# Graph attention on one core: the last group's remainders on GpSimd, seven slots ahead of the last projection

## Chip, cores, metric

One core of one Trainium2 chip. The metric is the device time of one execution in microseconds (us). Before the change the median of three runs is 274.92 us (274.70 to 274.93).

## The reference

One graph attention layer behind a layer norm, with 4096 nodes and 128 features:

```python
h = jnp.maximum(_layernorm(x, axis=-1), 0.0)
Wh = h @ W
s1, s2 = Wh @ a1, Wh @ a2
e = leaky_relu(s1[:, None] + s2[None, :], negative_slope=0.2)
att = softmax(where(adj > 0, e, -9e15), axis=1)
out = x + elu(att @ Wh)
```

`adj` is a 4096 by 4096 int32 matrix, 64 MB, and is read once.

## The kernel before

The exponential of a leaky ReLU of `s1 + s2` is one of two products, `exp(s1)·exp(s2)` or the same with slope 0.2, and the sign of `s1 + s2` says which. So attention is two sums of matmuls: one over the edges of one sign (bank A), one over the edges of the other (bank B), each of 0/1 masks in fp8 times the rows of `Wh` scaled by their factor `exp(s2)` or `exp(0.2·s2)`.

The nodes stand in 32 slots of 128, in 8 groups `g` of 4 slots. The output goes by 8 groups `w` of 4 tiles `b`; each tile is summed in two halves `hf` of 16 slots, so a group has 8 halves `r`. Each slot of a half is one matmul into A (`sum_a`) and one into B (`sum_b`). An operand row is `Y[:, s, a, :]` in fp16: the high part of a product (columns 0 to C, C = 129), and beside it the remainder, product minus high part.

**Preparation** runs group by group through all engines:
- TensorE: `turn_x(w)` transposes (L1099, L1100), `project(w)` multiplies by the weights (L1129), `sum_rows(g)` adds up the plain rows of group `g` for a mean that a node without neighbours would get (L1109).
- ScalarE: `store_hT` (L918), `factors(g)` (L935, exponentials of `s12`), `high(g)` (L940, high part into `Y`), and between them signs into `T_mem` (L923).
- VectorE: `read_s12` (L479), `scale_rows` (L489 and L493), and between them `code_edges` (L458, edges of half a tile as a byte), `mask_b` (L466, edges AND signs) and `mask_a` (L470, XOR with them), and some signs (`first_signs`, L506).
- GpSimd: the remainders of groups 0 to 6, four instructions each (L406), after `high(g)`. The remainder of group 7 is one VectorE instruction of all four slots (L609).

**The first group** has an order of its own: halves (0,0), (1,0), (0,1), (1,1), then the others. TensorE does the 32 matmuls of half 0 and the 32 of half 1, and then the first 8 slots of halves 2 and 3 (32 matmuls, the quarters), for which `quarter_masks` (L525, L527) makes masks of 8 slots of both tiles at once. Then come the other slots of halves 2 and 3, whose masks are made by `masks_behind_quarters` (L533, L536) and which need all of `Y`. Half 0 is awaited by `wait_for_half(0, 0)` just ahead of `group(0, ...)`: it wants the masks (`at_ready`), the `Y` of 16 slots, and the stored rows.

Each engine works through its own instructions in the order written, and engines meet by semaphores. `prod` is a ring of three groups. `LATE = 2`: the rows of the last two groups aren't summed by `sum_rows` but from `Y` in the first group's course: `sum_late_rows` (L1118, behind half 5), a copy of its result to `rowsum` by VectorE (L802), and two small matmuls that add and spread it (L1232, behind half 6).

**From group 1 on** a loop runs over `w`. TensorE does 256 matmuls a group, VectorE makes the masks of the halves to come, ScalarE the signs of the next group and the scaling of bank B (L997), GpSimd stores results (L424). SyncE loads `adj`.

Of the kernel before, what the change touches and what calls it, by code (L numbers as in the profile page):

```python
# [6 lines left out]
def build(nc, x, adj, adjT, W, a1, a2, out):  # L7
# [52 lines left out]

    ROWS = 2

    LATE = 2
    MAX_F16 = 65472.0

    DVE_SIGNS = (4, 2)
# [6 lines left out]
    with ctx:  # L73
# [34 lines left out]
        scale = early[:, 3 * D:4 * D].bitcast(i32)  # L108
        wa_prod = early[:, 4 * D:6 * D].rearrange("p (a d) -> p a d", a=2)
        a_row = early[0:1, 6 * D:8 * D]  # L110
        scratch = sb("scratch", [P, HR * GC + 3 * C], f32)
        h_sb = scratch[:, 0:HR * GC].rearrange("p (r s d) -> p r s d", r=HR, s=B)
        eneg = scratch[:, 0:GC].rearrange("p (s d) -> p s d", s=B)
        res = scratch[:, GC:2 * GC].rearrange("p (s d) -> p s d", s=B)
# [13 lines left out]
        invf = sb("invf", [P, G, B], f32)  # L128

        inv16 = sb("inv16", [P, LATE * B, 2], f16)  # L130
        rowsum = scratch[0:2, 2 * GC + C:2 * GC + 3 * C]
        meanS = sb("meanS", [P, C], f32)
        s12 = sb("s12", [P, S, 2], f32)
        shift = sb("shift", [P, 3], f32)
# [170 lines left out]
        def y_half(g, lo):  # L305

            return Y[:, slots(g), :, lo * C:(lo + 1) * C]
# [55 lines left out]
        @block.gpsimd  # L363
        def _(pool):
            pool.memset(ones[:, :], 1.0).then_inc(consts_set, 1)
            pool.memset(minushalf[:, :], -0.5).then_inc(consts_set, 1)
            pool.memset(meanS[:, D:C], 1.0).then_inc(consts_set, 1)
            pool.memset(mv[:, :, 2], EPS).then_inc(consts_set, 1)
            pool.memset(mv[:, :, 3], -1.0).then_inc(consts_set, 1)
            pool.memset(ident[:, :], 0.0).then_inc(consts_set, 1)  # L370
            pool.wait_ge(consts_set, 6)
            pool.affine_select(out=ident[:, :], in_=ident[:, :], compare_op=ALU.not_equal, fill=1.0,
                               base=0, pattern=[[-1, P]], channel_multiplier=1).then_inc(ident_ready, 1)

            def invert_std(w):
                pool.wait_ge(mv_done, (w + 1) * B)
                pool.tensor_tensor(rstd[:, slots(w)], mv[:, slots(w), 1], mv[:, slots(w), 2],
                                   ALU.add).then_inc(veps_ready, 1)
                pool.wait_ge(veps_ready, w + 1)
                pool.tensor_tensor(rstd[:, slots(w)], rstd[:, slots(w)], minushalf[:, slots(w)],  # L380
                                   ALU.pow).then_inc(rstd_ready, 1)

            pool.memset(negident[:, :], 0.0).then_inc(negident_step, 1)
            pool.wait_ge(negident_step, 1)
            pool.affine_select(out=negident[:, :], in_=negident[:, :], compare_op=ALU.not_equal, fill=-1.0,
                               base=0, pattern=[[-1, P]], channel_multiplier=1).then_inc(negident_step, 1)

            def shift_rows(w):
                pool.wait_ge(rstd_ready, w + 1)
                pool.tensor_tensor(offset[:, slots(w)], rstd[:, slots(w)], mv[:, slots(w), 3],  # L390
                                   ALU.mult).then_inc(minus_ready, 1)
                pool.wait_ge(minus_ready, w)
                pool.tensor_tensor(offset[:, slots(w)], offset[:, slots(w)], mv[:, slots(w), 0],
                                   ALU.mult).then_inc(offset_ready, 1)

            invert_std(0)
            invert_std(1)
            shift_rows(1)
            for w in range(2, AHEAD):
                invert_std(w)  # L400
            for g in range(G - 1):


                pool.wait_ge(high_ready, g + 1)
                for b in range(B):
                    pool.tensor_tensor(Y[:, g * B + b, :, C:2 * C], prod[:, g % RING, b], Y[:, g * B + b, :, 0:C],  # L406
                                       ALU.subtract).then_inc(y_ready, 1)
                if g + AHEAD < G:
                    invert_std(g + AHEAD)


            pool.wait_ge(s1T_ready, 1)
            pool.dma_start(s1_dram[:, :], s1T[:, :]).then_inc(s1_written, 16)
            pool.wait_ge(s1_written, 16)
            pool.dma_start(s1row[:, ROWS * GC:N],
                           s1_dram.rearrange("s p -> (s p)").partition_broadcast(P)).then_inc(rows_loaded, 16)

            pool.wait_ge(flag_ready, 1)
            usual = pool.value_load(flag[0:1, 0:1], min_val=0, max_val=1)
            with pool.If(usual > 0):  # L420
                pool.sem_inc(res_free, 1)
                with pool.Fori(0, G - 1) as w:
                    pool.wait_ge(res_ready, w + 1)
                    pool.dma_start(out_v[w], res.rearrange("p s d -> p (s d)")).then_inc(out_stored, 16)  # L424
                    pool.wait_ge(out_stored, w * 16 + 16)
                    pool.sem_inc(res_free, 1)
            with pool.Else():
                pool.wait_ge(y_ready, S - B)
                pool.wait_ge(rows_loaded, 16)
                pool.sem_inc(g_enter, 1)  # L430

        @block.vector
        def _(dve):
# [139 lines left out]
            for g in range(G):  # L573
                scale_rows(g)
                dve.reciprocal(invf[:, g, :], prod[:, g % RING, :, 0, D]).then_inc(inv_ready, 1)

                if g in (1, 2, 3):
                    code_edges(0, g - 1)
                if g == 4:
                    negate_s2(3)  # L580
                    first_signs(3, 1, 0, 0, DVE_SIGNS[0] // 2)
                if g == 5:
                    dve.wait_ge(dve_signs, DVE_SIGNS[0])
                    masks(0, 0)
                if g == 6:
                    masks(0, 1)
                if g + 1 < G:
                    read_s12(g + 1)

                if g == 0:  # L590
                    row_stats(3)
                    for a, extreme in enumerate((ALU.min, ALU.max)):
                        dve.tensor_reduce(exp_lim[:, a:a + 1], expo.bitcast(f32), AX.X, extreme).then_inc(lim_ready, 1)
                    for a in range(2):
                        dve.tensor_scalar(e_bias[:, a:a + 1], shift[:, 0:1], (1.0 - ALPHA, ALPHA - 1.0)[a], None,
                                          ALU.mult).then_inc(e_step, 1)
                if g == 4:
                    first_signs(3, 1, 0, DVE_SIGNS[0] // 2, DVE_SIGNS[0])
                if 1 <= g <= G - 4:
                    row_moments(g + 3)  # L600
                    row_stats(g + 3)
                if g == 7:
                    code_edges(0, 3)
                    quarter_masks()
            negate_s2(7)
            first_signs(7, 2, 0, B - DVE_SIGNS[1])
            dve.wait_ge(high_ready, G)
            dve.wait_ge(y_ready, S - B)
            dve.tensor_tensor(y_half(G - 1, 1), prod[:, (G - 1) % RING], y_half(G - 1, 0),  # L609
                              ALU.subtract).then_inc(y_ready, B)  # L610
            masks_behind_quarters()

            dve.wait_ge(s12_ready, G)
# [185 lines left out]
            masks(0, 6)  # L799
            choose_path()  # L800
            dve.wait_ge(late_summed, 1)
            dve.tensor_copy(rowsum[:, :], p_late).then_inc(rowsum_ready, 1)  # L802
            code_edges(0, 7)
            masks(0, 7)
            add_sums(0, RT)
# [262 lines left out]
        def _(pe):  # L1068
# [110 lines left out]
            project(1)  # L1179
            pe.wait_ge(negident_step, 2)  # L1180

            SUMMED = {3: (0,), 4: (1,), 5: (2,), 6: (3, 4), 7: (5,)}
            for w in range(ROWS, G):
                turn_x(w)
                if w == ROWS:
                    spread_s1(0)
                for g in SUMMED.get(w, ()):
                    sum_rows(g)
                project(w)
                if w == ROWS + 2:  # L1190
                    spread_s1(1)

            def group(w, first, last):
                for r in range(GH):
                    b, hf = part(w, r)
                    for j in range(HS // 2 if first and r in (2, 3) else 0, HS):
                        s = hf * HS + j
                        if not (last and r == GH - 1):
                            sum_a(r, b, s)

                        t = sum_b(r, b, s, first and b == 0)
# [24 lines left out]
                    if first and r == R + 1:  # L1226
                        sum_late_rows()
                    if first and r == R + 2:
                        pe.wait_ge(rowsum_ready, 1)
                        pe.wait_ge(mmB_ready, 1)  # L1230
                        for k in range(2):
                            t = nc.tensor.matmul(PX[:, 0:D], ones[0:2, :], rowsum[:, k * C:k * C + D], start=k == 0,  # L1232
                                                 stop=k == 1)
                        t.then_inc(last_mean_summed, 1)
                    if not ((first or last) and r + 1 == GH):
                        wait_for_half(w + (r + 1) // GH, (r + 1) % GH)

            wait_for_half(0, 0)
            group(0, True, False)
            pe.wait_ge(flag_ready, 1)  # L1240
            usual = pe.value_load(flag[0:1, 0:1], min_val=0, max_val=1)
# [83 lines left out]
```

## Time and profile before

| | us |
|---|---|
| median of the runs | 274.92 |
| the profiled execution | 274.6 |
| its span | 272.9 |
| TensorE busy | 263.6 |
| VectorE busy | 243.8 |
| ScalarE busy | 194.2 |
| GpSimd busy | 43.3 |

The rows below are from the profiled execution. Times are counted from the start of its span. PE is TensorE, PEld its weight load, DVE VectorE, ACT ScalarE, POOL GpSimd. A row of a timeline gives start, duration, engine, line, instruction, output and input, the count, and in brackets the idle time just before it with what ended it. Consecutive instructions of one form are merged into one row. Durations of instructions in a row overlap, since each engine is a pipeline: the next one starts before the one before it has ended.

### The profile page before, as it was taken

The numbers are of one execution on the slowest core, as the hardware profiler recorded it, in microseconds if no ns is written. First come the engines' busy times: TensorE is split into PE (matmuls) and PEld (weight loads), VectorE is DVE, ScalarE is ACT, GpSimd is POOL, SyncE is SP. The second block draws the span as 40 slices with busy tenths as digits, with TensorE's granted clock in tenths as the row PEclk, the third lists the DMA queues.
The fourth block names the chain that finished last, engine by engine and source line by source line (L and its number), as shares of the span: only waits on it lengthen the run. The fifth ranks groups of instructions, "written<-read, shape, count | busy, mean of one in ns | idle before, by whom it ended". The sixth has DMA issues, their size and how long they took to land.

```text
span 272.9 us, 6638 instructions
## 1 busy us (share of the span) xinstructions
PE 263.6 (97%) x2309; PEld 233.2 (85%) x2309; DVE 243.8 (89%) x493; ACT 194.2 (71%) x338; POOL 43.3 (16%) x68
## 2 busy tenths in 40 slices
PE   6999989999999999999999999999999999999992
PEld 5888988888888888888888888888888888888881
DVE  4899989998999989997999789978997899889984
ACT  2589999999999877787778777877787778001001
POOL 4389894110000100010001000100001000100000
PEclk9999999999999999999999999999999999999998
DMA  7999802579999897888697888898788869200100
GB/s 239 420 432 435 334 2 77 233 288 412 375 372 359 320 364 283 319 339 305 271 329 309 322 307 307 307 341 312 262 331 319 317 243 336 114 2 0 40 20 25
DMA packets 7525, 73.18 MB, mean 268 GB/s; under 512 B 902, under 2 KB 1556, under 8 KB 3028
## 3 DMA queue, kind: packets, MB, share of 16 engines
q1 hardware_dynamic: 6624, 69.47, 67.3%
q0 software_dynamic: 736, 3.42, 3.3%
q8 instruction: 10, 0.16, 0.2%
q10 hardware_dynamic: 148, 0.07, 0.1%
q14 instruction: 7, 0.06, 0.1%
HBM read 70.85 MB, written 2.11 MB: 267 GB/s over the span
## 4 chain that ended last, share of the span: by engine, by line
PE 78%; DVE 11%; issue 4%; ACT 3%; DMA 3%; ACTq 0%; DVEq 0%; POOLq 0%
PE PA L1145 18%; PE TP L1145 18%; PE PR L1149 18%; PE PB L1149 18%; DVE V L458 2%; DMA out<-scratch 2%; DVE BT L466 1%; ACT T_mem L923 1%; DMA BT<-in_a 1%; DVE V L470 1%; PE PT L1129 1%; DVE T_mem L506 1%; ACT WhM L935 1%; PE PJ L1072 1%; DVE fr L489 1%
## 5 line engine op out<-in xcount | busy, mean ns | idle before, releaser
L923 ACT ACTIVATE T_mem<-s1row,s (+1 forms) x250 | 157.5, 709 | 1.3 <-issue 0.9
L1145 PE MATMUL PA<-Y,V 128*128 128x258 f16 x512 | 113.7, 273 | 0.2 <-DVE V L527 0.2
L1149 PE MATMUL PB<-Y,BT 128*128 128x258 f16 x512 | 113.6, 273 | 0.0
L1149 PE MATMUL PR<-Y,BT 128*128 128x258 f16 x512 | 112.0, 273 | 0.2 <-DVE V L470 0.2
L1145 PE MATMUL TP<-Y,V 128*128 128x258 f16 x512 | 112.1, 273 | 0.0
L458 DVE TENSOR_SCALAR V<-adj_sb 128x2048 uint8<-128x2048 int32 x64 | 79.3, 1239 | 12.3 <-PE PR L1149 8.5
L1145 PEld LDWEIGHTS PA<-Y,V 128*128 128x128 fp8e4 x512 | 50.1, 98 | 6.9 <-DVE V L527 0.5
L1145 PEld LDWEIGHTS TP<-Y,V 128*128 128x128 fp8e4 x512 | 50.1, 98 | 6.6 <-issue 0.2
L1149 PEld LDWEIGHTS PR<-Y,BT 128*128 128x128 fp8e4 x512 | 50.0, 98 | 6.6 <-issue 0.4
L1149 PEld LDWEIGHTS PB<-Y,BT 128*128 128x128 fp8e4 x512 | 50.1, 98 | 6.2
L470 DVE TENSOR_TENSOR V<-V,BT 128x512 int32<-128x512 int32 x62 | 43.2, 696 | 0.3
L466 DVE TENSOR_TENSOR BT<-V,T_mem 128x512 int32<-128x512 int32 x62 | 42.8, 690 | 0.2
L424 POOL DMA_DIRECT2D out<-scratch x7 | 7.6, 1092 | 191.0 <-DVE scratch L672 191.0
L997 ACT ACTIVATE WhM<-PR,E 128x258 f32<-128x258 f32 x16 | 7.6, 473 | 22.0 <-PE PR L1149 21.9
L997 ACT ACTIVATE WhM<-PB,E 128x258 f32<-128x258 f32 x16 | 7.6, 473 | 21.8 <-PE PB L1149 21.8
L406 POOL TENSOR_TENSOR Y<-WhM,Y 128x258 f16<-128x258 f32 x28 | 22.4, 833 | 0.0
L1006 ACT ACTIVATE scratch<-scratch 128x128 f32<-128x128 f32 x4 | 1.2, 309 | 15.7 <-DVE scratch L694 13.1
L437 DVE BATCH_NORM_STATS2 stats<-x_sb 128x6 f32<-128x128 f32 x32 | 6.9, 276 | 3.8 <-DMA x_sb<-in_x 3.8
L1100 PE MATMUL TP<-negident,mv 128*128 128x128 f32 x48 | 9.3, 275 | 0.0
L1099 PE MATMUL TP<-ident,x_sb 128*128 128x128 f32 x48 | 9.3, 275 | 0.0
L940 ACT ACTIVATE Y<-WhM 128x1032 f16<-128x1032 f32 x8 | 8.5, 1064 | 0.8 <-DVE WhM L493 0.8
L380 POOL TENSOR_TENSOR rstd<-rstd,minushalf 128x4 f32<-128x4 f32 x8 | 8.9, 1118 | 0.6
(134 smaller groups left out, 187.0 us busy)
## 6 DMA issues: line engine op xcount, KB each, us to landing
adj_sb<-in_adjT SPq DMA_DIRECT2D x30, 2048.0 KB, 7.7
adj_sb<-in_adjT SPq DMA_DIRECT2D x4, 1024.0 KB, 9.9
x_sb<-in_x SPq DMA_DIRECT2D x8, 256.0 KB, 4.3
out<-scratch POOLq DMA_DIRECT2D x7, 256.0 KB, 3.2
s1row<-s_rows POOLq DMA_DIRECT2D x1, 1536.0 KB, 10.8
out<-scratch SPq DMA_DIRECT2D x4, 64.0 KB, 1.6
BT<-in_W ACTq DMA_DIRECT2D x1, 64.0 KB, 3.1
BT<-in_a ACTq DMA_DIRECT2D x2, 0.5 KB
```

The source lines that it names most:

```text
L380: pool.tensor_tensor(rstd[:, slots(w)], rstd[:, slots(w)], minushalf[:, slots(w)], ALU.pow).then_inc(rstd_ready, 1)
L406: pool.tensor_tensor(Y[:, g * B + b, :, C:2 * C], prod[:, g % RING, b], Y[:, g * B + b, :, 0:C], ALU.subtract).then_inc(y_ready, 1)
L458: dve.tensor_scalar(V[:, r % R, :], adj_sb[:, b, hf * HC:(hf + 1) * HC], 0.0, float(EDGE), ALU.is_gt, ALU.mult).then_inc(v_ready, 1)
L466: dve.tensor_tensor(half_words(BT, r), half_words(V, r), signs, ALU.bitwise_and).then_inc(bt_ready, 1)
L470: dve.tensor_tensor(half_words(V, r), half_words(V, r), half_words(BT, r), ALU.bitwise_xor).then_inc(at_ready, 1)
L923: act.activation(T8[:, (w + 1) % 2, s, :], s1row[:, bass.ds(w * GC, GC)], ACT.Sign, bias=s12[:, s, 1:2]).then_inc(signs_ready, count)
L940: act.activation(y_half(g, 0), prod[:, g % RING], ACT.Copy).then_inc(high_ready, 1)
L997: act.activation(partB[:, b, :], PB[b % 2][:, 0:2 * C], ACT.Copy, scale=E[:, 1, bass.ds(w * B + b, 1)]).then_inc(partB_ready, 1)
L1099: nc.tensor.matmul(TP[:, b * P:(b + 1) * P], x_sb[:, s, :], ident[:, :], start=True, stop=False)
L1100: t = nc.tensor.matmul(TP[:, b * P:(b + 1) * P], mv[:, s, 0:1].to_broadcast([P, P]), negident[:, :], start=False, stop=True)
L1145: return nc.tensor.matmul(PA[b % 2][:, 0:2 * C], fp8_slot(V, r, s % HS), Y[:, s, 0, 0:2 * C], start=s == 0, stop=s == S - 1)
L1149: return nc.tensor.matmul(PB[b % 2][:, 0:2 * C], fp8_slot(BT, r, s % HS), Y[:, s, 1, 0:2 * C], start=s == 0 and not beside, stop=s == S - 1)
```

## The change

Group 7's remainders go to GpSimd, slot by slot, like those of the other groups; VectorE's single instruction and its waits go. In the preparation VectorE reads `s12` of the next group between `mask_b` and `mask_a` of halves 0 and 1, instead of behind both. TensorE awaits half 0 ahead of `project(7)` and does its first seven slots there (14 matmuls). `sum_rows(5)` goes (`LATE` is 3), so `sum_late_rows` has 12 matmuls instead of 8. VectorE adds the two parts of its result in two instructions, and one small matmul spreads it instead of two. `scratch` is one column smaller.

```diff
-    LATE = 2
+    EARLY = 7
+    LATE = 3
...
-        scratch = sb("scratch", [P, HR * GC + 3 * C], f32)
+        scratch = sb("scratch", [P, HR * GC + C + D], f32)
...
-        rowsum = scratch[0:2, 2 * GC + C:2 * GC + 3 * C]
+        rowsum = scratch[0:2, 2 * GC + C:2 * GC + C + D]
...
-            for g in range(G - 1):
+            for g in range(G):
                 pool.wait_ge(high_ready, g + 1)
...
-                pool.wait_ge(y_ready, S - B)
+                pool.wait_ge(y_ready, S)
...
                 if g == 5:
                     dve.wait_ge(dve_signs, DVE_SIGNS[0])
-                    masks(0, 0)
-                if g == 6:
-                    masks(0, 1)
+                if g in (5, 6):
+                    mask_b(0, g - 5)
                 if g + 1 < G:
                     read_s12(g + 1)
+                if g in (5, 6):
+                    mask_a(0, g - 5)
...
             first_signs(7, 2, 0, B - DVE_SIGNS[1])
-            dve.wait_ge(high_ready, G)
-            dve.wait_ge(y_ready, S - B)
-            dve.tensor_tensor(y_half(G - 1, 1), prod[:, (G - 1) % RING], y_half(G - 1, 0),
-                              ALU.subtract).then_inc(y_ready, B)
             masks_behind_quarters()
...
-            dve.tensor_copy(rowsum[:, :], p_late).then_inc(rowsum_ready, 1)
+            dve.tensor_copy(rowsum[:, :], p_late[:, 0:D]).then_inc(rowsum_ready, 1)
+            dve.wait_ge(rowsum_ready, 1)
+            dve.tensor_tensor(rowsum[:, :], p_late[:, C:C + D], rowsum[:, :], ALU.add).then_inc(rowsum_ready, 1)
...
-            SUMMED = {3: (0,), 4: (1,), 5: (2,), 6: (3, 4), 7: (5,)}
+            SUMMED = {3: (0,), 4: (1,), 5: (2,), 6: (3, 4)}
...
                 for g in SUMMED.get(w, ()):
                     sum_rows(g)
+                if w == G - 1:
+                    wait_for_half(0, 0)
+                    for s in range(EARLY):
+                        sum_a(0, 0, s)
+                        sum_b(0, 0, s, True)
                 project(w)
...
-                    for j in range(HS // 2 if first and r in (2, 3) else 0, HS):
+                    begun = (EARLY, 0, HS // 2, HS // 2)[r] if first and r < R else 0
+                    for j in range(begun, HS):
...
-                        pe.wait_ge(rowsum_ready, 1)
+                        pe.wait_ge(rowsum_ready, 2)
                         pe.wait_ge(mmB_ready, 1)
-                        for k in range(2):
-                            t = nc.tensor.matmul(PX[:, 0:D], ones[0:2, :], rowsum[:, k * C:k * C + D], start=k == 0,
-                                                 stop=k == 1)
-                        t.then_inc(last_mean_summed, 1)
+                        nc.tensor.matmul(PX[:, 0:D], ones[0:2, :], rowsum[:, :], start=True,
+                                         stop=True).then_inc(last_mean_summed, 1)
...
-            wait_for_half(0, 0)
             group(0, True, False)
```

## Rows read from the trace of the kernel before

**Rows 1.** The page, part 1: busy us of each engine.

```profile
PE 263.6 (97%) x2309; PEld 233.2 (85%) x2309; DVE 243.8 (89%) x493; ACT 194.2 (71%) x338; POOL 43.3 (16%) x68
```

**Rows 2.** Waits, whole span: us in total, times, longest.

```profile
DVE V L458 <- PE PR L1149: 8.5, 11, 1.2
```

**Rows 3.** Timeline of TensorE, 36 to 50 us.

```profile
36.09 1.06 PE L1109 MATMUL PB<-WhM,invf 128*128 128x128 f32 x8
37.87 1.16 PE L1129 MATMUL PJ<-Wext,T_mem 128*128 128x130 f32 x8 [0.72 <-ACT T_mem L918]
...
46.30 0.28 PE L1145 MATMUL PA<-Y,V 128*128 128x258 f16 x1 [0.23 <-DVE V L527]
...
49.90 0.27 PE L1145 MATMUL PA<-Y,V 128*128 128x258 f16 x1
```

**Rows 4.** Timeline of VectorE, 34 to 50 us, and one row at 64.57.

```profile
34.38 0.66 DVE L466 TENSOR_TENSOR BT<-V,T_mem 128x512 int32<-128x512 int32 x1
35.08 1.05 DVE L470 TENSOR_TENSOR V<-V,BT 128x512 int32<-128x512 int32 x1
...
38.55 1.10 DVE L466 TENSOR_TENSOR BT<-V,T_mem 128x512 int32<-128x512 int32 x1
...
41.37 0.53 DVE L489 TENSOR_TENSOR fr<-WhM,rstd 128x8 f32<-128x8 f32 x1 [0.56 <-ACT WhM L935]
41.93 1.23 DVE L493 TENSOR_TENSOR WhM<-PJ,fr 128x1024 f32<-128x1024 f32 x1
...
43.15 1.64 DVE L458 TENSOR_SCALAR V<-adj_sb 128x2048 uint8<-128x2048 int32 x1
44.83 0.69 DVE L525 TENSOR_TENSOR BT<-V,T_mem 128x512 int32<-128x512 int32 x1
45.55 0.69 DVE L527 TENSOR_TENSOR V<-V,BT 128x512 int32<-128x512 int32 x1
...
46.35 0.88 DVE L506 TENSOR_SCALAR T_mem<-s1row,stats 128x512 int8<-128x512 f32 x2
47.15 1.23 DVE L609 TENSOR_TENSOR Y<-WhM,Y 128x1032 f16<-128x1032 f32 x1
...
49.06 0.69 DVE L536 TENSOR_TENSOR V<-V,BT 128x512 int32<-128x512 int32 x1
...
64.57 0.69 DVE L470 TENSOR_TENSOR V<-V,BT 128x512 int32<-128x512 int32 x1
```

**Rows 5.** Timeline of GpSimd in narrow stretches, single remainders (L406).

```profile
21.10 1.62 POOL L406 TENSOR_TENSOR Y<-WhM,Y 128x258 f16<-128x258 f32 x1
...
34.41 1.18 POOL L406 TENSOR_TENSOR Y<-WhM,Y 128x258 f16<-128x258 f32 x1
...
36.59 0.68 POOL L406 TENSOR_TENSOR Y<-WhM,Y 128x258 f16<-128x258 f32 x1
...
39.06 1.12 POOL L406 TENSOR_TENSOR Y<-WhM,Y 128x258 f16<-128x258 f32 x1
...
43.07 0.64 POOL L406 TENSOR_TENSOR Y<-WhM,Y 128x258 f16<-128x258 f32 x1
```

**Rows 6.** Timeline of ScalarE, 35 to 45 us.

```profile
35.39 0.70 ACT L923 ACTIVATE T_mem<-s1row,s 128x512 int8<-128x512 f32 x1
36.24 0.49 ACT L935 ACTIVATE WhM<-s,shift 128x4 f32<-128x4 f32 x2
...
37.25 0.58 ACT L918 ACTIVATE T_mem<-TP 128x512 f32<-128x512 f32 x1
...
43.69 1.06 ACT L940 ACTIVATE Y<-WhM 128x1032 f16<-128x1032 f32 x1
```

**Rows 7.** The chain that ended last, pieces of TensorE: start, us, what.

```profile
61.26 0.97 PE PJ L1118 x8
...
65.85 0.64 PE PT L1232 x4
```

**Rows 8.** Stretch 267.7 to 270.2: length, TensorE busy, granted clock, DMA share, GB/s.

```profile
267.70:270.20 2.50, 0.00 (x0) 1.00 0.12 33
```

## The prediction

> **What bounds the kernel now.** I read the page's busy shares first [rows 1]: TensorE is busy 97% of the span, VectorE 89%. Such a share says that a second saved on TensorE counts nearly everywhere, but not that it counts in the stage that is edited, so the waits come next [rows 2]. The longest wait between the two is VectorE's for TensorE, 8.5 us in 11 waits at L458, nearly all in the loop; TensorE has none there. So whatever TensorE gains or loses up to the loop reaches the end whole. Third I read TensorE's timeline where the change lies [rows 3]: `sum_rows(5)` at 36.09, a hole of 0.72 us (it waits for ScalarE's copy L918), `project(7)` at 37.87, then `group(0)`; a stop of 0.23 us for the quarter masks at 46.30; the next halves at 49.90. From 46.30 to 49.90 are 32 matmuls, 0.11 us each and 0.07 over.
>
> Two rows carry the judgement. TensorE resumes at 46.30, 0.06 us behind the end of L527 (45.55 + 0.69 = 46.24) [rows 3, 4]: the start of the quarters is **set by VectorE**. So the matmuls that the change does earlier count only if VectorE makes the quarter masks earlier too. Therefore the fourth view is VectorE's timeline [rows 4], and since GpSimd gets new work beside it, GpSimd's one by one [rows 5].
>
> **How VectorE and GpSimd stand to each other.** In rows 4 the same mask takes 0.66 to 0.69 us (34.38, 44.83, 45.55, 49.06), but 1.05 and 1.10 (35.08, 38.55) while GpSimd makes remainders. GpSimd's remainder takes 0.68 at 36.59 and 0.64 at 43.07, but 1.18, 1.12 and 1.62 at 34.41, 39.06 and 21.10 [rows 5]. The starts fit together: the mask issued at 38.55 ends at 39.65, that is 0.59 behind the start of the remainder at 39.06; the coding of an edge tile (L458) issued at 43.15 ends at 44.79, 1.08 behind the end of GpSimd's last remainder (43.07 + 0.64 = 43.71). I read this as **taking turns**: each waits until the other's running instruction is through. The prices: a remainder alone holds 0.60 to 0.64 us; with a mask in between the next one comes 1.05 to 1.09 later, with an L458 1.59 later (21.10 + 1.62, less the overlap of 0.03). A mask ends 0.59 behind its turn, L458 1.08 behind, the small product L489 0.07 behind. The scaling L493, which reads PSUM, takes 1.23 beside GpSimd too and takes no turn (41.93).
>
> The Trainium skill (SBUF — State Buffer, "Who interferes with whom") says that VectorE and GpSimd share one pair of ports under an exclusive lock, which is held for the whole instruction, and that a VectorE operation with two SBUF inputs contends with GpSimd's reads. The trace agrees on the turns, but a mask delays a remainder by 0.45 to 0.49, not by its whole 0.69. By the rule taken word for word the turns below would each be 0.1 to 0.2 longer and the sum about 0.4 us larger (an estimate).
>
> **The change part by part.**
>
> 1. *Masks (0,0) and `read_s12(6)`.* `mask_b` stays at 34.38. `s12(6)`, 0.15 us from PSUM, comes at about 34.97 and is ready at 35.12, not at 36.2. `mask_a` is issued at 35.10, gets the same turn (35.55) and ends at 36.13 as before: cost nothing. ScalarE is busy with a sign until 36.00 (35.39 and 0.61 to the next) [rows 6], so its factors start at 36.00 instead of 36.24. L489 can be issued at 36.53; the turn is at 36.59, so it ends at 36.66, one turn (0.63 us) earlier than before. If it misses by 0.06, it gets the old turn.
>
> 2. *TensorE ahead of `project(7)`.* Removed: `sum_rows(5)`, 8 matmuls by 0.11, 0.88 us. Added: 14 matmuls (7 slots, two banks), 1.54 us. They wait for `at_ready`, so they run from 36.19 to 37.73. `project(7)` then starts at about 37.73, against 37.87: the hole of 0.72 and the removed sum pay for the 14. Queued behind this new wait is `project(7)`; with `mask_a` unchanged it isn't held. The hidden work shows as 14 fewer matmuls ahead of the quarters.
>
> 3. *`read_s12(7)` and the last scaling.* Mask (0,1) is issued at 37.91, gets the turn at 38.46, ends at 39.05; `s12(7)` is ready at 39.13 and `mask_a` ends at 40.14 (in the other case of step 1: 39.7 and 40.7). ScalarE's queue is full from 36.00: factors 0.39, sign 0.61, hT copy 0.48, two signs 1.22, the copy `high(6)` 0.96, a sign 0.61 (the durations of rows 6, each less the 0.1 by which neighbours overlap), 4.27 together. It reaches `factors(7)` at 40.28; 0.49 and 0.03 later L489 is issued at 40.81. GpSimd's turns are then at 40.60 and 41.20 in the one case, 40.15 and 41.20 in the other, so it runs at 41.20 in both, and L493 at 41.30: **0.63 us earlier** than 41.93 [rows 4].
>
> 4. *From the last scaling to the quarter masks.* L458 is issued 1.22 later, 42.53. GpSimd's turns from 41.20 are 41.83, 42.43, 43.07: it gets 43.07 and ends at 44.15 (before: 44.79). Here lies the difference. Before, GpSimd was out of work at 43.71 [rows 5] and both quarter masks ran alone (0.69 each). Now its last old remainder lasts to 44.66 (43.07 + 1.59), and the last group's four follow at once, as `high(7)` is ready at about 44.2 (43.69 + 1.06, 0.56 earlier) [rows 6]. L525 gets 44.66 and ends at 45.25. L527 is issued at 45.28, gets 45.75 and ends at **46.34**, against 46.24. The gain of 0.63 is given back in two turns of 0.4 to 0.5 us and something over. TensorE starts the quarters at 46.40, against 46.30. It has run out of work at 44.2 to 44.3, so its wait of 0.23 becomes some 2.1 us.
>
> 5. *To the next halves.* GpSimd: 45.75, 46.80, 47.59, end 48.38 (the signs L506 hold 0.19 us each, half of the 0.40 between the two at 46.35, my estimate). VectorE: signs until 47.91, L533 gets 48.38, L536 alone from 49.00 to 49.69. The removed L609 (1.23 us at 47.15) pays for these turns: the last mask was ready at 49.06 + 0.69 = 49.75. TensorE reaches this point at 46.40 + 3.52 = 49.92, behind both, so it starts at 49.92 to 49.99 against 49.90: 0.02 to 0.09 later.
>
> 6. *The late row sums.* `sum_late_rows` gets 12 matmuls for 8 at 0.11: +0.44 on TensorE's full stretch (0.97 for 8) [rows 7]. The mean's matmul is one for two: two of four passes go. They stand 0.11 apart in 0.64 with start and end, so −0.22. VectorE makes a copy and an addition for one copy, some 0.2 us and a semaphore more, and waits 0.44 longer for the sum; its mask of the last half was ready at 65.26 (64.57 + 0.69 [rows 4]) and TensorE came to it at 66.49 (65.85 + 0.64 [rows 7]), so this is hidden. Were that cover gone, it would cost at most 0.6.
>
> **The sum:** 0.02 to 0.09, + 0.44, − 0.22 = 0.24 to 0.31; I take 0.3. The profiled execution is 274.6 us (span 272.9, 1.7 outside it), the median of the runs 274.92. So 274.9 in a profiled execution and **275.2** as the median.
>
> **Unknown costs.** Whether the four new remainders take turns with the quarter masks as the old ones do with plain masks: from 0 (all masks alone) to one more turn each. The shape of the masks differs, the operands are alike; I take the rows at 35.08 and 38.55 as nearest. One turn more or less is 0.6 us. For a gain beyond that there would have to be neither turns nor L458's wait.
>
> **The rivals.**
>
> *A: the locks don't bite.* For it: the quarter masks alone take 0.69, and `high(7)` could be late enough for GpSimd to stand still. Against: 0.47 us lie between 44.2 and 44.66. Priced with no turn from L458 on: 42.53 to 43.65, L525 to 44.37, L527 to 45.10, TensorE at 45.16, so −1.14 + 0.22 = −0.9, **274.0**. With one turn fewer only: −0.5 + 0.22, that is 274.6. Chance 0.18, some two thirds of it below 274.4.
>
> *B: one turn more (slower).* The last mask or the last remainder gets a turn later, or ScalarE or GpSimd stands a little otherwise so that L525 misses 44.66. For it: the wait at 46.30 is on VectorE, and the cover in step 5 is only 0.2 us. It decides from the point where L527 ends after 46.6 or L536 after 49.9. Price 0.6: **275.8**. Chance 0.18.
>
> *C: TensorE's clock (slower).* TensorE stands still for 2.1 us, more than anywhere since its start. If the granted clock fell from 2.4 to 1.2 GHz for the 32 quarter matmuls, they would cost up to 3.5 us more: up to **278.7**. Against: behind its last matmul (267.7) the granted clock is still 1.00 over 2.5 us without any matmul [rows 8]. Chance 0.04.
>
> *D: the change doesn't start early.* If `at_ready` came a turn late, the 14 matmuls would hold `project(7)` by up to 0.5 us. But `s12(7)` is ready a full 1.1 us before ScalarE wants it, so this gives the forecast again, 275.2; it is within its chance.
>
> **How the numbers follow.** The forecast (with D) has 0.60, A 0.18, B 0.18, C 0.04. Differences under 0.2% (0.55 us) are about what a measurement of this kernel can't tell from no change. Faster by more: 0.13, most of A. Slower by more: 0.19, nearly all of B and C. Same: the rest, 0.68. The range leaves out C and the far end of A and B: 274.2 to 275.9.
>
> **What the profile will show.** Right: L493's last at about 41.3; L458 behind it at 1.6 us; L525 and L527 at 1.0 to 1.1 us each, with remainders at 1.05 to 1.1 beside them; a wait of TensorE for L527 of about 2 us, ending near 46.4; the next halves near 49.9; L1118 with 12 matmuls. Wrong: quarter masks at 0.69 beside a busy GpSimd (A), a new wait of TensorE at L536 or the last remainder (B), a granted clock under 1.00 between 44 and 52 (C), or a wait for L470 in the first group.

## The result, and the profile after

The changed kernel takes 275.01 us (median of 21 runs, 274.00 to 275.94), the kernel before in the same rounds 274.34 (21 runs, 273.54 to 275.18). The ratio is 1.003 with a 95% interval from 1.0019 to 1.0041: **slower by 0.5 to 1.1 us**. The profiled execution takes 275.65 us, its span is 273.9.

The 21 runs are of two kinds. Beside each time stands the mean clock granted to TensorE over the execution. In 11 it is 0.994 to 0.996, and these take 274.00 to 275.01 us, mean 274.59. In 10 it is 0.989 to 0.991, and these take 275.38 to 275.94 us, mean 275.70. The profiled execution is of the second kind (0.990). No execution lies between 275.01 and 275.38, and the median, 275.01, is the slowest of the 11. The kernel before has a mean of 274.38.

Busy times and waits of the changed kernel; the columns of a wait are us in total, times, longest us:

```profile
PE 263.7 (96%) x2303; PEld 232.5 (85%) x2303; DVE 243.8 (89%) x493; ACT 194.3 (71%) x338; POOL 48.0 (18%) x72
```

```profile
DVE V L460 <- PE PR L1150: 8.4, 10, 1.5
...
PE PA L1146 <- DVE V L529: 2.0, 1, 2.0
```

Against [rows 1, 2] GpSimd has 4.7 us more and the loop's wait is the same. New is one stop of TensorE of 2.0 us, for the second quarter mask (L525 and L527 of before are now L527 and L529). TensorE's timeline behind it, which answers to [rows 3]:

```profile
45.81 0.28 PE L1146 MATMUL PA<-Y,V 128*128 128x258 f16 x1 [2.00 <-DVE V L529]
...
46.41 0.42 PE L1150 MATMUL PB<-Y,BT 128*128 128x258 f16 x1
46.62 0.42 PE L1146 MATMUL PA<-Y,V 128*128 128x258 f16 x1
...
49.79 0.27 PE L1150 MATMUL PR<-Y,BT 128*128 128x258 f16 x1
...
51.00 0.27 PE L1146 MATMUL PA<-Y,V 128*128 128x258 f16 x1
```

The first matmuls are 0.11 us apart, from 46.4 to 49.6 they are 0.21 to 0.22 apart, then 0.11 again. The stretches say why; the columns are length, TensorE busy (instructions), granted clock, DMA share, GB/s:

```profile
43.80:45.80 2.00, 0.01 (x1) 1.00 0.71 147
46.30:49.70 3.40, 3.40 (x19) 0.50 0.99 424
49.80:51.00 1.20, 1.20 (x13) 1.00 0.47 191
```

The granted clock was 0.50, that is 1.2 of 2.4 GHz, for 3.4 us that begin 0.5 us behind the end of the stop. Half of 3.4 us is 0.6% of the span, as much as lies between a mean clock of 0.995 and one of 0.989: so a mean of 0.991 or less is taken below as the sign of one such fall (an estimate). From 45.81 to 51.00 are 5.19 us for work that took 3.60 us before (46.30 to 49.90 in [rows 3]).

VectorE's timeline, which answers to [rows 4]:

```profile
33.82 0.66 DVE L468 TENSOR_TENSOR BT<-V,T_mem 128x512 int32<-128x512 int32 x1
34.40 0.16 DVE L481 TENSOR_TENSOR s<-PT,rstd 128x8 f32<-128x8 f32 x1
34.52 1.05 DVE L472 TENSOR_TENSOR V<-V,BT 128x512 int32<-128x512 int32 x1
35.94 0.17 DVE L491 TENSOR_TENSOR fr<-WhM,rstd 128x8 f32<-128x8 f32 x1 [0.38 <-ACT WhM L936]
...
40.73 1.22 DVE L495 TENSOR_TENSOR WhM<-PJ,fr 128x1024 f32<-128x1024 f32 x1
...
41.95 1.67 DVE L460 TENSOR_SCALAR V<-adj_sb 128x2048 uint8<-128x2048 int32 x1
43.66 1.01 DVE L527 TENSOR_TENSOR BT<-V,T_mem 128x512 int32<-128x512 int32 x1
44.70 1.05 DVE L529 TENSOR_TENSOR V<-V,BT 128x512 int32<-128x512 int32 x1
...
45.85 1.50 DVE L508 TENSOR_SCALAR T_mem<-s1row,stats 128x512 int8<-128x512 f32 x2
47.49 0.91 DVE L535 TENSOR_TENSOR BT<-V,T_mem 128x512 int32<-128x512 int32 x1
48.49 0.69 DVE L538 TENSOR_TENSOR V<-V,BT 128x512 int32<-128x512 int32 x1
```

This execution started up 0.56 us faster (the first mask at 33.82, not 34.38), so the steps are compared from that mask. The last scaling comes 6.91 us behind it (before 7.55), and the quarter masks end 11.93 behind it (before 11.86). VectorE gained 0.64 us and gave back 0.71: 0.68 in two masks of 1.01 and 1.05 us that took 0.69 each before, and 0.03 in the coding of edges (L460, 1.67 us; before L458, 1.64).

### The profile page after: what moved, and what is told of

Read it like the earlier page. It is cut to its first block, busy times and chain, and to the rows that moved or that the text cites. A ratio compares the mean times of both kernels' runs of the same rounds, so it can differ in the third digit from the quotient of the medians.

```text
span 273.9 us, 6628 instructions
## 1 busy us (share of the span) xinstructions
PE 263.7 (96%) x2303; PEld 232.5 (85%) x2303; DVE 243.8 (89%) x493; ACT 194.3 (71%) x338; POOL 48.0 (18%) x72
## 4 chain that ended last, share of the span: by engine, by line
PE 83%; DVE 7%; ACT 5%; issue 2%; DMA 1%; POOL 0%; ACTq 0%; DVEq 0%
PE PA L1146 20%; PE PB L1150 20%; PE TP L1146 20%; PE PR L1150 20%; ACT T_mem L924 2%; DVE V L460 1%; DMA x_sb<-in_x 1%; DVE stats L439 1%; DVE T_mem L508 1%; ACT Y L941 1%; ACT T_mem L919 1%; ACT WhM L936 1%; DVE fr L491 1%; ACT scratch L947 1%; DVE WhM L495 1%
## 5 line engine op out<-in xcount | busy, mean ns | idle before, releaser
L1150 PE MATMUL PB<-Y,BT 128*128 128x258 f16 x512 | 114.9, 275 | 0.0
L460 DVE TENSOR_SCALAR V<-adj_sb 128x2048 uint8<-128x2048 int32 x64 | 79.3, 1239 | 11.9 <-PE PR L1150 8.4
L408 POOL TENSOR_TENSOR Y<-WhM,Y 128x258 f16<-128x258 f32 x32 | 27.1, 881 | 0.0
```

What stands on the lines that cost most here:

```text
L460: dve.tensor_scalar(V[:, r % R, :], adj_sb[:, b, hf * HC:(hf + 1) * HC], 0.0, float(EDGE), ALU.is_gt, ALU.mult).then_inc(v_ready, 1)
L1150: return nc.tensor.matmul(PB[b % 2][:, 0:2 * C], fp8_slot(BT, r, s % HS), Y[:, s, 1, 0:2 * C], start=s == 0 and not beside, stop=s == S - 1)
```

## The experiments

**Theory 1 (the clock):** TensorE runs out of work, stands still for 2.0 us waiting for masks that the change made no earlier, and in a share of the executions the granted clock falls behind that. The rest of the change is worth 0.2 to 0.3 us against it. **Theory 2:** the low clock of the profile is no part of the median; the turns of VectorE and GpSimd and the longer late sum make up the 0.3%. The diffs below are against the changed kernel where nothing else is said, and leave out lines that only follow from those shown. A ratio is against the kernel before, run in the same set.

### The stop filled

```diff
+                        pe.wait_ge(prod_ready, G - 1)
+                        keep_busy(PT[:, 0, :], 9)
                         for rr in (2, 3):
                             pe.wait_ge(quarter_at_ready, 1)
```

> The changed kernel with nine more float32 matmuls of 128 columns, whose result nobody reads, in the stop ahead of the quarters (9 by 0.22 = 2.0 us). It takes out idle time of TensorE and nothing else. Theory 1 (the clock): in the profile of the change the granted clock fell to half from 46.3 to 49.6 us, behind a stop of 2.0 us, which costs 1.65 us in those executions in which it happens; with the stop filled the clock stays at 1.00, the quarters start about 0.06 us behind L529 and run at 0.11 us a matmul, and the median is 0.2 to 0.3 us above before (ratio 1.001). Theory 2 (the clock of that one profile is no part of the median; the turns of VectorE and GpSimd and the extra late sum make the 0.3%): the ratio stays 1.003.

Measured: 274.49 us (12 runs), ratio 1.0009 (0.9996 to 1.0023), no execution below a clock of 0.994. TensorE's timeline and stretches of this kernel:

```profile
43.62 2.17 PE L1073 MATMUL PT<-ones 128*128 128x128 f32 x18
45.79 0.28 PE L1146 MATMUL PA<-Y,V 128*128 128x258 f16 x1
```

```profile
43.50:45.80 2.30, 2.30 (x22) 1.00 0.65 135
45.80:49.30 3.50, 3.50 (x32) 1.00 0.94 393
```

The quarters start at the same place (45.79) and now take 3.5 us. More work on the bounding engine gives a lower ratio (1.0009; the change had 1.003). This is theory 1's number. The two were measured in different sets and their intervals just touch (up to 1.0023, from 1.0019), so the clock carries the reading more than the times do: 1.00 behind the filled stop, and no low clock in 12 executions. The edit takes away nothing but idle time of TensorE; its added wait held nothing up (the dummy matmuls begin at 43.62, where TensorE's work ended).

### Fewer early slots

```diff
-    EARLY = 7
+    EARLY = 0
```

> The changed kernel with EARLY = 0: TensorE still waits for half 0 ahead of the last projection, but does none of its matmuls there. The stop ahead of the quarters shrinks from 2.0 to about 0.8 us, its end stays where it is, as VectorE sets it. Theory 1 (the clock): granted clock 1.00 there, ratio 1.001, the same as with dummy matmuls, so the seven early slots are worth less than nothing. Theory 2: without the clock, ratio 1.003 as in the change, and any use that the early slots have is lost.

Measured: 274.28 us (12 runs), ratio 1.0007 (0.9994 to 1.0019), lowest clock 0.995. The stop was 0.56 us (0.8 expected). With `EARLY = 3`:

> The changed kernel with EARLY = 3. The stop ahead of the quarters is 1.5 us (0.56 with none, 2.0 with seven), its end is the same. Theory 1: executions at full clock stand at 1.001 as with EARLY 0 and 7; the share in which the clock falls is lower than the 10 of 21 of the change, or nil. If the clock falls as often as with seven, the length of this one stop is not what decides.

Measured: 274.33 us (12 runs), ratio 1.0002 (0.9989 to 1.0015), lowest clock 0.995. The stop was 1.23 us (1.5 expected). As long as nothing fills the stop, the seven early slots buy nothing: without them the kernel isn't slower, and with seven the low clock comes.

### sum_rows(5) in the stop

```diff
-    LATE = 3
+    LATE = 2
...
+                        sum_rows(5)
                         for rr in (2, 3):
                             pe.wait_ge(quarter_at_ready, 1)
```

> The changed kernel with LATE = 2: sum_rows(5) is back, but behind the second half, in the stop, not ahead of the last projection (0.88 us of real work in it), and the late row sum has 8 matmuls again (0.44 us less on TensorE's full stretch). Theory 1: a stop of 1.1 us, clock 1.00, and -0.22 + 0.07 = about 0.15 us below before, ratio 0.9995. Theory 2 (clock of no weight): only the 0.44 us go, ratio 1.0014.

Measured: 273.94 us (12 runs) against 273.95, ratio 0.9995 (0.998 to 1.0009). Theory 1's 0.9995 is met, theory 2's 1.0014 lies outside the interval. The stop was 1.11 us, lowest clock 0.994.

### One part alone

Against the kernel before, `read_s12` between the masks and nothing else:

```diff
-                    masks(0, 0)
-                if g == 6:
-                    masks(0, 1)
+                if g in (5, 6):
+                    mask_b(0, g - 5)
                 if g + 1 < G:
                     read_s12(g + 1)
+                if g in (5, 6):
+                    mask_a(0, g - 5)
```

> The kernel before with read_s12 between mask_b and mask_a alone. Turns as read from the trace: the last L493 0.63 us earlier behind the first mask, L458 about 1.6 us long, L525 one turn (about 1.0 us), L527 alone (0.69), so the quarter masks end 0.27 us earlier (45.97 on the clock of the kernel before); TensorE has work until 46.07 and starts the quarters about 0.2 us earlier: ratio 0.999. Rival (no turns): L525 and L527 at 0.69 each, masks 0.63 us earlier, the same ratio as TensorE is the bound then.

Measured: 273.93 us (12 runs) against 273.95, ratio 0.9995 (0.998 to 1.0009): too wide to tell 0.999 from 1. The profile tells the two readings apart, in VectorE's timeline of this kernel:

```profile
34.89 0.66 DVE L466 TENSOR_TENSOR BT<-V,T_mem 128x512 int32<-128x512 int32 x1
...
44.73 1.01 DVE L525 TENSOR_TENSOR BT<-V,T_mem 128x512 int32<-128x512 int32 x1
45.77 0.69 DVE L527 TENSOR_TENSOR V<-V,BT 128x512 int32<-128x512 int32 x1
```

One mask waits a turn, the other doesn't; they end 11.57 us behind the first mask, 0.29 earlier than before (0.27 expected with turns, 0.63 without). That mask waits for a remainder of group 6, since the last scaling comes earlier and GpSimd isn't through yet; group 7's remainders are on VectorE in this kernel.

Group 7's remainders on GpSimd and nothing else (against the kernel before):

```diff
-            for g in range(G - 1):
+            for g in range(G):
...
-            dve.wait_ge(high_ready, G)
-            dve.wait_ge(y_ready, S - B)
-            dve.tensor_tensor(y_half(G - 1, 1), prod[:, (G - 1) % RING], y_half(G - 1, 0),
-                              ALU.subtract).then_inc(y_ready, B)
```

> The kernel before with group 7's remainders on GpSimd alone. Theory (turns): GpSimd is out of work at 43.71 on the clock of the kernel before and takes the first new remainder when high(7) is ready, about 44.77, just ahead of L525 (issued 44.83). L525 and L527 then wait a turn each and take 1.0 to 1.2 us, the quarter masks end at about 47.0 instead of 46.24, and TensorE, which has work until 46.07, waits 1.0 us: 0.7 to 0.8 us slower, ratio 1.0027. If L525 comes first, one turn only: 0.25 us, ratio 1.001. Rival (no turns, GpSimd's work is beside): ratio 1.000 or below, as VectorE is rid of 1.2 us.

Measured: 274.52 us (12 runs) against 274.30, ratio 1.0009 (0.9997 to 1.002). VectorE's and GpSimd's timelines of this kernel:

```profile
45.26 0.69 DVE L525 TENSOR_TENSOR BT<-V,T_mem 128x512 int32<-128x512 int32 x1
45.99 1.05 DVE L527 TENSOR_TENSOR V<-V,BT 128x512 int32<-128x512 int32 x1
```

```profile
45.26 1.23 POOL L406 TENSOR_TENSOR Y<-WhM,Y 128x258 f16<-128x258 f32 x1 [1.12 <-ACT Y L936]
```

The mask and the first new remainder were issued at the same hundredth. The mask came first and ran in 0.69, the remainder took 1.23, and the second mask waited: the case of one turn. TensorE's stop grew from 0.23 to 0.58 us, by 0.35 where 0.25 was expected. So in the profile this part costs although it frees VectorE of an instruction of 1.2 us; the times alone aren't clear of no difference.

The early slots and the late sum of three groups alone (with the change's edits to that sum), against the kernel before:

```diff
-    LATE = 2
+    EARLY = 7
+    LATE = 3
...
+                if w == G - 1:
+                    wait_for_half(0, 0)
+                    for s in range(EARLY):
+                        sum_a(0, 0, s)
+                        sum_b(0, 0, s, True)
```

> The kernel before with the seven early slots and LATE = 3 alone: VectorE and GpSimd as before. The quarter masks end where they did, so the slots done early turn into a stop of TensorE of 1.9 to 2.0 us. Theory 1 (the clock): in a share of the executions the granted clock falls there (mean clock of the execution 0.990 instead of 0.995) and those are 1.1 to 1.6 us longer, the others 0.2 us above before; together about 1.003, as the whole change. Theory 2 (what costs is the work on VectorE and GpSimd): ratio 1.001.

Measured: 274.62 us (12 runs) against 274.30, ratio 1.0006 (0.9994 to 1.0017). **Theory 1's number was missed here.** No execution was below 0.994. The stop came out at 1.74 us, not 1.9 to 2.0. So the early slots alone didn't bring the fall in 12 executions; the part of GpSimd and VectorE adds a quarter of a microsecond to the stop.

The changed kernel with the remainders back on VectorE:

```diff
-            for g in range(G):
+            for g in range(G - 1):
...
+            dve.tensor_tensor(y_half(G - 1, 1), prod[:, (G - 1) % RING], y_half(G - 1, 0),
+                              ALU.subtract).then_inc(y_ready, B)
```

> The changed kernel with group 7's remainders back on VectorE in one instruction. Turns: L525's mask waits one turn (1.0 us), L527's runs alone (0.69), so the quarter masks end 0.37 us earlier than in the change, and TensorE's stop is about 1.65 us instead of 2.0. Executions at full clock: 0.0 us against before (0.22 more work, 0.2 to 0.3 earlier quarters). Theory 1: this shorter stop has fewer executions with the clock falling, or none; ratio 1.000 to 1.002.

Measured: 273.98 us (12 runs) against 274.30, ratio 0.9992 (0.9981 to 1.0003), lowest clock 0.993 with 274.02 us, so no fall. The stop was 1.65 us, as worked out. The ratio is a little under the 1.000 to 1.002 that were expected; by the means this kernel is 0.28 us below before. VectorE's timeline:

```profile
33.96 0.66 DVE L468 TENSOR_TENSOR BT<-V,T_mem 128x512 int32<-128x512 int32 x1
...
43.81 1.01 DVE L527 TENSOR_TENSOR BT<-V,T_mem 128x512 int32<-128x512 int32 x1
44.85 0.69 DVE L529 TENSOR_TENSOR V<-V,BT 128x512 int32<-128x512 int32 x1
```

The first quarter mask still takes 1.01 us, the second 0.69. So of the change's two long masks the first is the price of the earlier scaling, and only the second, 0.36 us longer, that of group 7's remainders on GpSimd.

### The stop by its length

The changed kernel again, with one dummy matmul in the stop (`keep_busy(PT[:, 0, :], 1)` in place of 9), and with a longer stop:

```diff
                                   ALU.bitwise_xor).then_inc(quarter_at_ready, 1)
+                dve.wait_ge(s12_ready, G)
+                for k in range(B):
+                    t = dve.tensor_reduce(rec[:, k:k + 1], s12[:, :, 1], AX.X, ALU.max)
+                t.then_inc(quarter_at_ready, 1)
...
-                            pe.wait_ge(quarter_at_ready, 1)
+                            pe.wait_ge(quarter_at_ready, 2)
```

> The changed kernel itself again, beside the others on one chip. Theory (the clock decides over a mix of two kinds of execution): mean granted clock near 0.990 in about half of the executions and 0.994 to 1.000 in the rest; the first kind 1.1 us longer; full-clock executions 0.2 to 0.3 us above before; ratio 1.003. If no execution has the low clock here, the ratio is 1.001.

> The changed kernel with one dummy float32 matmul in the stop: 0.22 us less idle, 1.78 us instead of 2.00, everything else at its place. Theory: the length of the stop decides; with 1.78 us the share of executions with the low clock goes to none or few (none of 12 at 1.74 us in the early slots alone), ratio 1.001. Rival: what decides is something else of the change beside the stop (GpSimd's work, the order of the copies); then about half of the executions still have the low clock, ratio 1.003.

> The changed kernel with four small reductions of VectorE behind the second quarter mask, for which TensorE waits too: the stop is some 0.4 us longer, about 2.4 us. Theory: the low clock comes in more than half of the executions; those at full clock are 0.6 to 0.7 us above before, the others 1.1 to 1.6 more; ratio 1.005 to 1.007. Rival (the share doesn't hang on the length): half of them, ratio 1.0045.

Measured, on one chip: the change 274.96 us (12 runs, ratio 1.0026, 1.0014 to 1.0038), one dummy 274.55 (12 runs, 1.0008, 0.9996 to 1.002), the longer stop 276.03 (6 runs, 1.0052, 1.0033 to 1.0072), all against 274.24. TensorE's timelines, of the change, of one dummy, of the longer stop:

```profile
46.72 0.28 PE L1146 MATMUL PA<-Y,V 128*128 128x258 f16 x1 [2.00 <-DVE V L529]
```

```profile
46.76 0.28 PE L1146 MATMUL PA<-Y,V 128*128 128x258 f16 x1 [1.78 <-DVE V L529]
```

```profile
46.24 0.28 PE L1150 MATMUL PA<-Y,V 128*128 128x258 f16 x1 [2.38 <-DVE rec L533]
```

Executions in which the mean granted clock was 0.991 or less, by the length of the stop in the kernel's profile:

| stop, us | executions | with the low clock |
|---|---|---|
| 0.20, 0.56, 0.58, 0.76, 1.11, 1.23, 1.65, 1.74, 1.78 | 12 each | 0 |
| 2.00 | 21 and 12 | 10 and 2 |
| 2.38 | 6 | 4 |

(0.20, 0.58, 0.76 and 1.11 are the stops of the `read_s12` run, the GpSimd run, the version below and `sum_rows(5)` in the stop. The kernel before, with 0.23, had no low clock in its 99 executions beside these runs.)

With one dummy no execution had the low clock, as with nine. On this chip alone that is 0 of 12 against 2 of 12, which may be chance; 4 of 6 at 2.38 us against 0 of 12 at 1.78 is hardly chance (some 1 in 200, worked out from the counts). In all these runs the low clock came only with the stops of 2.00 us and 2.38 us. The rival, something else of the change, has the dummy run against it, which leaves all the rest in place, and the longer stop, which adds nothing but waiting of TensorE and small VectorE work.

The repetition of the change missed its expectation in two ways. The low clock came in 2 of 12 executions, not in half. And the 10 at full clock stand 0.55 us above before, not 0.2 to 0.3 (274.80 and 274.25 by the means). So there the ratio of 1.0026 was reached with only 0.12 us of it from the difference of the two kinds, and the times alone don't show the clock as its cause. The profiled execution, one at full clock, began its first mask at 34.73, late:

```profile
34.73 0.66 DVE L468 TENSOR_TENSOR BT<-V,T_mem 128x512 int32<-128x512 int32 x1
```

```profile
46.70:50.20 3.50, 3.48 (x32) 1.00 0.91 389
```

Counted from that mask to the end of the span, the start-up, which the change doesn't touch, drops out:

| | first mask | from it to the end of the span | low clock |
|---|---|---|---|
| before | 34.38 | 238.5 | no |
| change, repeated | 34.73 | 238.7 | no |
| one dummy | 34.77 | 238.6 | no |
| stop filled | 33.80 | 238.5 | no |
| change, first profile | 33.82 | 240.1 | yes |
| longer stop | 33.88 | 240.8 | yes |

So the change is 0.15 us above before at full clock and 1.56 us with the fall, and the start-up moves single executions by up to 1 us beside that. With these two numbers the change would be 0.8 us above before in the first set (10 of 21) and 0.4 in the repetition (2 of 12), an estimate; measured are 0.74 and 0.67 by the means, each within 0.3 of it.

### The parts that helped

The changed kernel with both `sum_rows(5)` in the stop and the remainders on VectorE:

```diff
-    LATE = 3
+    LATE = 2
...
-            for g in range(G):
+            for g in range(G - 1):
...
+            dve.tensor_tensor(y_half(G - 1, 1), prod[:, (G - 1) % RING], y_half(G - 1, 0),
+                              ALU.subtract).then_inc(y_ready, B)
...
+                        sum_rows(5)
```

> A version made of the parts that helped: read_s12 between the masks, the seven early slots, sum_rows(5) in the stop (LATE = 2), one small matmul for the mean, and group 7's remainders on VectorE in one instruction. Quarter masks 0.27 us earlier than before, one matmul (0.22 us) less on TensorE's full stretch, a stop of 0.76 us, clock 1.00: 0.5 us faster than before, ratio 0.9982. Rival: the tail (the last half waits for VectorE, and that for a result's store) takes part of it back: 0.999.

Measured: 273.57 us (12 runs) against 274.24, ratio 0.998 (0.9967 to 0.9992), lowest clock 0.994, a stop of 0.76 us. It beats both kernels. The parts weren't separated here: whether the early slots are worth anything once work stands in the stop would need this version with `EARLY = 0`, which wasn't run.

## Why the prediction was right, and where it was not

The time, 275.01 us, lies within 274.2 to 275.9 and near the forecast of 275.2. That nearness is luck. The forecast was 0.3 us on top of 274.92, the median of three runs; over 21 runs the kernel before has 274.34, and the change is 0.67 above that. Two errors, a start 0.58 too high and a difference 0.4 too small, cancelled. And 275.2 lies in the gap between the two kinds of execution, where none of the 21 is. I forecast no difference that can be measured, with 0.68, and the change is slower beyond that; slower had 0.19. The working of the masks and turns was right; the judgement of TensorE's clock was wrong.

**The step that failed is rival C.** The sum put the clock at nothing. I named TensorE's clock as a rival, with its place and cause, and gave it 0.04, because the granted clock was still 1.00 over 2.5 us without a matmul behind the end [rows 8]. That row didn't bear the conclusion. In the stage itself the low clock came behind a stop of 2.0 us, in 12 of 33 executions, and 0.5 us late, when matmuls ran again. A row that shows the clock high during a stop doesn't show that it stays high behind it; the tail of the kernel has nothing behind it that could have shown this. Its size was off too: I gave up to 3.5 us, for all 32 matmuls at half clock. Measured are 3.4 us at half clock, in which some 16 matmuls ran: about 1.6 us on TensorE. In the times the two kinds of execution differ by 1.11 us (275.70 against 274.59).

**Step 1:** right. `s12` came at 34.40 between the masks, the second mask took its 1.05 us as before, and L491 got the earlier turn, 0.17 us long and not 0.53.

**Step 2:** right. TensorE's first early slot came 1.89 us behind the first mask (35.71; 1.81 forecast) and the stop ahead of the quarters was 2.00 us (2.1 forecast).

**Steps 3 and 4:** right. Forecast was the last scaling 0.63 us earlier and the masks 0.10 later; measured 0.64 and 0.07. The turns carry it: L527 and L529 of the change took 1.01 and 1.05 us beside GpSimd, as said, and the two masks of the parts alone behaved as the turns have it, in both cases (0.69 and 1.05, or 1.01 and 0.69).

**Step 5:** right at full clock. The last mask was ready at 49.18 in the profile, and TensorE, had it run at 0.11 us a matmul, would have come at about 49.3. No wait for it appears.

**Step 6:** right. The late sum has 12 matmuls at 1.41 us where 8 took 0.97, and the mean's matmul two passes at 0.41 where four took 0.64 (+0.44 and −0.23; forecast +0.44 and −0.22). The chain of the changed kernel, which answers to [rows 7]:

```profile
62.36 1.41 PE PJ L1119 x12
...
67.40 0.41 PE PT L1239 x2
```

**The sum:** 0.24 to 0.31 us without the clock. The 11 executions at full clock are 0.21 us above before (274.59 and 274.38), the stop filled 0.22 by the means of its runs, one dummy 0.28. From the first mask on the profiles give 0.15. Only the repetition's 10 at full clock are off, at 0.55. The rest of the first set's difference is 10 of 21 times 1.11, which is 0.53: with the 0.21 this makes the 0.74 of the means (275.12 and 274.38), as it must, since all three are from the same runs.

**Rivals A and B** did not happen: the turns were as many as forecast.

The Trainium skill's rule on the shared ports (SBUF — State Buffer, "Who interferes with whom"), taken word for word, would have made the masks end some 0.4 us later (the prediction's estimate); measured is an end within 0.03 us of the forecast from rows (11.93 us behind the first mask, 11.96 forecast), so the shorter hold was the right one.

**A reading that was too strong** is "whatever TensorE gains or loses up to the loop reaches the end whole". The fallen profile takes 5.19 us for the 32 quarter matmuls and the one at full clock 3.53 (46.72 to 50.25), 1.66 less; but from the end of the quarters to the end of the span they take 222.90 and 223.15. So 0.25 us of the loss came back behind it. The prediction also says that TensorE has no wait for VectorE in the loop; the profile of before has one of 0.2 us, for the mask of the last half. It follows a result's store of 4.70 us in the chain and isn't in the change's profiles, so a later TensorE may find some slack there; this is argued, not tried.

**What stays open.** Why the two kinds differ by 1.41 us from the first mask on (240.08 and 238.67) but only by 1.11 in the times. It fits that the fall comes in executions that start up early, as both fallen profiles did (33.82 and 33.88), while the late ones stay among those at full clock; this would also make the 0.55 of the repetition too high. But the start-up is known of profiled executions alone, and these are too few for a proof. And an early start isn't enough: the stop filled (33.80) and the remainders back on VectorE (33.96) started as early and didn't fall. Why some executions with the same stop fall and others don't, stays open.

## What to carry to other kernels

Work moved ahead of a wait that another engine sets doesn't shorten anything; it makes the wait longer, and a long stop of TensorE has a price of its own behind it, which comes only in some executions. Put such work into the stop, or fill it. And before an operation goes to the idle engine, look at whom it takes turns with, and what that one is making just then: here four instructions off the critical path made a mask on it 0.36 us longer.

## What was not expected of the hardware

The granted clock fell 0.5 us behind the end of a stop of 2.0 us, not in it, and stayed at half for 3.4 us although TensorE was busy again. In the profile of the longer stop the matmuls are 0.21 us apart from 46.97 to 50.19, which is 0.7 us behind its end and for about as long. The low clock came in 12 of 33 executions of the kernel whose profiles show 2.00 us, in 4 of 6 at 2.38 and in none of 12 at 1.78.

One profile of such a kernel doesn't tell how its other executions run: of the two profiles of the change, one has the fall and the other hasn't. The mean granted clock beside every run does (0.988 to 0.991 against 0.993 and more). The Trainium skill (TensorE: Matmul & The Clock Gate, "Part 1: The HAM clock gate") calls the gate's two levels binary; the stretches agree, with 1.00 and 0.50 and nothing between.
